# Attention of seven head pairs in 64-row tiles of TensorE

## The diff under test

In the first seven groups every matmul of the attention now contracts 64 rows. A weighted sum over 128 keys becomes two matmuls, one per row tile, whose partial sums go to two banks (4 and 5); VectorE adds the two before it normalises (`add_row_sums`, `normalize_rows`). A projection piece is made by both row tiles into one bank: the upper row tile does its share in one phase (four quarters, one or two per tile step), the lower row tile adds its share in the next phase, while the upper one is at the next piece in the other bank (6 and 7). That leaves two score buffers (banks 0-1 and 2-3) for these groups. The order goes by tile and not by batch: scores of tile t+1, one or two projection quarters, weighted sums of tile t-2 (t-3 for the first tile of a slot). The last group keeps the old form.

```diff
-UNITS_BY_BATCH = [min(2 * NPIECE, -(-2 * NPIECE * (b + 1) // BATCHES_PER_GROUP))
-                  for b in range(BATCHES_PER_GROUP)]
+ROW_TILES = (NG - 1) * TILES_PER_GROUP
+ROW_PIECES = (NG - 1) * NPIECE
+FIRST_TILES = [g * TILES_PER_GROUP + j * (j + 1) for g in range(NG - 1) for j in range(NSB)]
+WEIGHTED_AT = {}
+for _t in range(ROW_TILES):
+    WEIGHTED_AT.setdefault(_t + (3 if _t in FIRST_TILES else 2), []).append(_t)
+
+
+def _quarters_by_step():
+
+    made, done = [], 0
+    for g in range(NG - 1):
+        owed = 0
+        for t in range(TILES_PER_GROUP):
+            step = [divmod(done, 4)]
+            done += 1
+            if g * TILES_PER_GROUP + t - 2 in FIRST_TILES:
+                owed += 1
+            if owed and done % 4:
+                step.append(divmod(done, 4))
+                done += 1
+                owed -= 1
+            made.append(step)
+    made.append([(ROW_PIECES, 0), (ROW_PIECES, 1)])
+    made.append([(ROW_PIECES, 2), (ROW_PIECES, 3)])
+    return made
+
+
+QUARTERS_AT = _quarters_by_step()
 
 
...
+def slot_ending(t):
+
+    g, k = divmod(t, TILES_PER_GROUP)
+    if 0 <= g < NG - 1 and k % 2 and k // 2 in SLOT_END:
+        return g, SLOT_END.index(k // 2)
+    return None
+
+
+def score_bank(tile):
+    return 2 * (tile % 2) if tile < ROW_TILES else 2 * (tile % 3)
 
 
...
+        def row_sums(r):
+            return ps[:, 4 + r, 0:260].rearrange("p (s h c) -> p s h c", s=2, h=2)
+
         def piece_bank(g, n):
-            return 5 if g == 0 and n % 2 else 7
+            if g == 0:
+                return 5 if n % 2 else 7
+            return 6 + n % 2
 
 
         @block.sync
...
                             project(0, n, 1)
                     gate_tiles(s - 1)
 
-            def scores(b):
...
+            def score_tile(tile):
+                g, nt = divmod(tile, TILES_PER_GROUP)
+                j, i = SLOT_TILES[nt]
+                half = i == 2 * j + 1
+                q0, nq = (256 * j + 128, 128) if half else (256 * j, 256)
+                for kk in range(2):
+                    kb = 2 * i + kk
+                    for h in range(2):
+                        pr = slice(64 * h, 64 * h + 64)
+                        m = t.matmul(ps[:, score_bank(tile) + h, kk * nq:kk * nq + nq],
+                                     kt[pr, g % 2, kb * 128:(kb + 1) * 128],
+                                     qt[pr, g % 2, q0:q0 + nq], start=True, stop=True,
+                                     tile_position=(64 * h, 0))
+                        if kk == 0 and h == 0:
+                            if tile == ROW_TILES + 2:
+                                m._wait_ge(sum_ok, NSB * (NG - 1))
+                            elif tile >= ROW_TILES + 3:
+                                m._wait_ge(exp_ok, tile - 2)
+                            elif tile >= 2:
+                                m._wait_ge(exp_ok, tile - 1)
+                m.then_inc(qk_ok, 1)
+
+            def piece_quarter(q, r, quarter):
+
+                g, n = 1 + q // NPIECE, q % NPIECE
+                kind, p = PIECES_NEXT[n]
+                bank = ps[:, piece_bank(g, n), :]
+                rows = slice(64 * r, 64 * r + 64)
+                if kind == "v":
+                    tok = (4 * p + quarter) * 128
+                    for dc in range(DC):
+                        yield t.matmul(bank[:, quarter * 128:(quarter + 1) * 128],
+                                       xatt[rows, dc, tok:tok + 128],
+                                       wsl[rows, g % 2, 2, dc, :],
+                                       start=(r == 0 and quarter == 0 and dc == 0),
+                                       stop=(r == 1 and dc == DC - 1),
+                                       tile_position=(64 * r, 0), skip_group_check=True)
+                else:
+                    for dc in (2 * quarter, 2 * quarter + 1):
+                        if kind == "k":
+                            w = wsl[rows, g % 2, 1, dc, :]
+                            rhs = xatt[rows, dc, p * 512:(p + 1) * 512]
+                        else:
+                            w = wsl[rows, g % 2, 0, dc, :]
+                            rhs = own_cols(xatt[rows, dc, :], 2 * p, 2)
+                        yield t.matmul(bank, w, rhs, start=(r == 0 and dc == 0),
+                                       stop=(r == 1 and dc == DC - 1),
+                                       tile_position=(64 * r, 0), skip_group_check=True)
+
+            def project_rows(phase, quarter):
+
+                upper = phase < ROW_PIECES
+                lower = phase >= 1
+                if quarter == 0 and upper:
+                    if phase % NPIECE == 0:
+                        t.wait_ge(w_cv, WINDEX[("w", 1 + phase // NPIECE, 2)] + 1)
+                    t.wait_ge(proj_ev, NPIECE + max(phase - 1, 0))
+                a = piece_quarter(phase, 0, quarter) if upper else None
+                b = piece_quarter(phase - 1, 1, quarter) if lower else None
+                small = [PIECES_NEXT[x % NPIECE][0] == "v" for x in (phase, phase - 1)]
+                rounds = 8 if (small[0] or not upper) and (small[1] or not lower) else 2
+                each = [8 // rounds if x else 2 // min(rounds, 2) for x in small]
+                up = low = None
+                for k in range(rounds):
+                    for _ in range(each[0] if upper else 0):
+                        up = next(a)
+                    for n in range(each[1] if lower else 0):
+                        low = next(b)
+                        if quarter == 0 and k == 0 and n == 0:
+                            low._wait_ge(upper_ok, phase)
+                if upper and quarter == 3:
+                    up.then_inc(upper_ok, 1)
+                if lower and quarter == 3:
+                    low.then_inc(proj_ok, 1)
+
+            def weighted_rows(tile):
+                g, nt = divmod(tile, TILES_PER_GROUP)
+                j, i = SLOT_TILES[nt]
+                slot = NSB * g + j
+                if i == 0:
+                    if g:
+                        t.wait_ge(proj_ev, NPIECE * g + NKQ + j + 1)
+                    elif j == 0:
+                        t.wait_ge(ones_ok, 1)
+                    if slot >= 1:
+                        t.wait_ge(sum_ok, slot)
+                if i >= 2 * j:
+                    t.wait_ge(mask_ok, 2 * slot + (i - 2 * j) + 1)
+                else:
+                    t.wait_ge(exp_ok, tile + 1)
+                half = i == 2 * j + 1
+                nq = 128 if half else 256
+                for kk in range(2):
+                    kb = 2 * i + kk
+                    for s in ((1,) if half else (0, 1)):
                         for h in range(2):
+                            c0 = 512 * h + kk * nq + (0 if half else 128 * s)
+                            for r in range(2):
+                                rows = slice(64 * r, 64 * r + 64)
+                                m = t.matmul(row_sums(r)[:, s, h, :],
+                                             pt[rows, tile % 6, c0:c0 + 128],
+                                             vg[rows, g % 2, kb, 65 * h:65 * h + 65],
+                                             start=(kb == 0 and s == 0 and h == 0),
+                                             stop=(kb == 4 * j + 1 + 2 * s),
+                                             tile_position=(64 * r, 0),
+                                             skip_group_check=True)
+                m.then_inc(pv_ok, 1)
 
...
+            t.wait_ge(proj_ev, NPIECE)
+            t.wait_ge(gate_exp, 1)
+            score_tile(0)
+            for step in range(ROW_TILES):
+                g = (step + 1) // TILES_PER_GROUP
+                if (step + 1) % TILES_PER_GROUP == 0:
+                    t.wait_ge(proj_ev, NPIECE * g + NKQ)
+                score_tile(step + 1)
+                for phase, quarter in QUARTERS_AT[step]:
+                    project_rows(phase, quarter)
+                for tile in WEIGHTED_AT.get(step, ()):
+                    weighted_rows(tile)
+            score_tile(ROW_TILES + 1)
+            for step in (ROW_TILES, ROW_TILES + 1):
+                for phase, quarter in QUARTERS_AT[step]:
+                    project_rows(phase, quarter)
+                for tile in WEIGHTED_AT[step]:
+                    weighted_rows(tile)
+
...
+            def add_row_sums(g, j, chain):
+                slot = NSB * g + j
+                v.wait_ge(pv_ok, TILES_PER_GROUP * g + 2 * SLOT_END[j] + 2)
+                dst = sums[:, slot % 2, :]
+                v.tensor_copy(dst, ps[:, 4, 0:260]).then_inc(dve_chain, 1)
+                v.wait_ge(dve_chain, chain + 1)
+                v.tensor_tensor(dst, dst, ps[:, 5, 0:260], ALU.add).then_inc(sum_ok, 1)
+                return chain + 1
+
+            def normalize_rows(g, j, chain):
+                slot = NSB * g + j
+                v.wait_ge(sum_ok, slot + 1)
+                if slot >= 4:
+                    wait_slot(v, slot - 4)
```

(81 more changed lines are left out.)

## The computation

```python
x = x + layernorm(attn(layernorm(x)))        # 16 heads of 64, causal
x = x + layernorm(ffn(layernorm(x)))         # 3072 hidden, int8-valued weights
# attn:
x = rmsnorm(x, norm_w)
q, k, v = x @ Wq, *split(x @ Wkv)
a = softmax(causal(q @ k.T * 64 ** -0.5)) @ v
out = (sigmoid(x @ Wg) * a) @ Wout
# ffn:
h = silu(x @ w_gate.T / 127) * (x @ w_up.T / 127);  y = h @ w_down.T / 127
```

## Where the time went without the edit

| | us |
|---|---|
| median of 3 runs | 1285.22 |
| profiled execution: span of its slowest core (core 4) | 1298.3 |
| spans of its 8 cores | 1274.1 to 1298.3 |
| TensorE matmuls busy, core 4 | 1222.6 (94%) |
| TensorE weight loads busy | 720.5 (55%) |
| ScalarE busy | 668.8 (52%) |
| VectorE busy | 465.5 (36%) |
| chain that ended last: share of TensorE | 86% |
| 320 to 400 us: TensorE, ScalarE busy | 78.79 and 68.85 of 80 |

### Profiler output for the unedited kernel

One profiled execution on the slowest core, in us unless ns is written; L12 is line 12 of the kernel. 1 busy time (PEld: TensorE's weight loads), 2 busy tenths in 40 slices (PEclk: granted clock), 3 DMA queues, 4 the chain that ended last, 5 costly groups with the idle time before them and its releaser, 6 DMA issues.

```text
span 1298.3 us, 31193 instructions; the slowest of 8 cores (1274.1 to 1298.3 us)
## 1 busy us (share of the span) xinstructions
PE 1222.6 (94%) x12544; PEld 720.5 (55%) x12544; DVE 465.5 (36%) x933; ACT 668.8 (52%) x764; POOL 258.6 (20%) x320
## 2 busy tenths in 40 slices
PE   2889999999999999999969898999999999999997
PEld 1664585776857667685745453444444444444443
DVE  5864224343333423333325655622211221122222
ACT  4665777888888888888856550111111111112111
POOL 2022212213121311320006487600000100010001
PEclk9777889999999999999979998999999999999999
DMA  8763443544445453541031225941344044314401
GB/s 265 216 205 108 152 151 97 188 132 155 152 133 176 140 183 121 175 153 28 9 104 38 72 83 153 319 147 49 130 146 146 36 145 160 114 49 162 149 31 65
DMA packets 70813, 170.03 MB, mean 131 GB/s; under 512 B 24208, under 2 KB 24464, under 8 KB 70672
## 3 DMA queue, kind: packets, MB, share of 16 engines
q1 hardware_dynamic: 70672, 168.04, 40.3%
HBM read 136.55 MB, written 27.26 MB: 126 GB/s over the span
## 4 chain that ended last, share of the span: by engine, by line
PE 86%; DVE 5%; POOL 3%; DMA 2%; issue 2%; SPq 1%; ACT 1%; DVEq 0%; POOLq 0%; ACTq 0%
PE ps L709 25%; PE ps L540 14%; PE ps L731 12%; PE ps L584 10%; PE ps L615 10%; PE ps L530 9%; PE ps L625 3%; DVE bst_sb L816 1%; POOL x L457 1%; DMA xt<-x 1%; DMA oall<-on 1%; PE ps L694 1%; PE ps L510 1%; DVE bsr L911 1%; PE ps L635 0%
## 5 line engine op out<-in xcount | busy, mean ns | idle before, releaser
L774 ACT ACTIVATE pt<-ps 128x1024 bf16<-128x1024 f32 x576 | 529.2, 974 | 132.8 <-PE ps L584 123.7
L709 PE MATMUL ps<-x2t,gu 128*128 128x512 bf16 x1536 | 334.4, 379 | 0.4 <-DVE x2t L931 0.4
L709 PEld LDWEIGHTS ps<-x2t,gu 128*128 128x128 bf16 x1536 | 149.5, 98 | 178.9 <-issue 0.5
L793 ACT ACTIVATE sil<-ps 128x512 bf16<-128x512 f32 x96 | 57.3, 597 | 301.1 <-PE ps L709 301.1
L540 PE MATMUL ps<-xatt,wsl 128*128 128x512 bf16 x768 | 204.9, 399 | 4.9 <-DVE kt L839 3.9
L615 PEld LDWEIGHTS ps<-vg,pt 128*128 128x128 bf16 x4352 | 170.4, 98 | 62.8 <-issue 35.2
L615 PE MATMUL ps<-vg,pt 128*128 128x65 bf16 x4352 | 186.9, 195 | 10.5 <-DVE on L903 8.1
L584 PE MATMUL ps<-qt,kt 64*128 64x256 bf16 (+1 forms) x2304 | 173.9, 271 | 2.5 <-ACT gates_sb L762 1.9
L731 PE MATMUL ps<-wd,hT 128*128 128x512 bf16 x720 | 156.1, 379 | 0.0
L987 DVE TENSOR_TENSOR hT<-sil,ps 128x512 bf16<-128x512 bf16 x96 | 66.0, 687 | 250.1 <-ACT sil L793 250.1
L530 PE MATMUL ps<-wsl,xatt 128*128 128x128 bf16 x2048 | 138.8, 224 | 0.3 <-DVE vg L845 0.2
(11 more groups left out here) (56 smaller groups left out, 626.6 us busy)
## 6 DMA issues: line engine op xcount, KB each, us to landing
gu<-gub SPq DMA_DIRECT2D x96, 512.0 KB, 3.5
xt<-x SPq DMA_DIRECT2D x32, 512.0 KB, 6.8
stage<-wqkv SPq DMA_DIRECT2D x24, 512.0 KB, 5.0
stage<-wgate SPq DMA_DIRECT2D x24, 512.0 KB, 6.2
stage<-wup SPq DMA_DIRECT2D x24, 512.0 KB, 6.5
gub<-wbf SPq DMA_DIRECT2D x48, 256.0 KB, 5.8
stage<-wdown SPq DMA_DIRECT2D x24, 512.0 KB, 5.9
rowbuf<-x SPq DMA_DIRECT2D x16, 512.0 KB, 4.2
```

The lines of the kernel that those rows point to most:

```text
L709: m = t.matmul(ps[:, 2 * (n % 2) + w, :], gu[:, n % 4, w, dc, :], x2t[:, c, dc, :], start=(dc == 0), stop=(dc == DC - 1))
L774: a.activation(out=dst, in_=src, func=AF.Exp, scale=0.125)._wait_ge(qk_ok, tile + 1).then_inc(exp_ok, 1)
L793: a.activation(out=sil[:, n % 2, :], in_=ps[:, 2 * (n % 2), :], func=AF.Silu, scale=DEQ).then_inc(silu_ok, 1)
```

## Timing with the edit

Run time went up by 8.5%.

The changed kernel takes 1393.01 us (median) against 1284.01 us for the kernel before on the same chip: a ratio of 1.0845, with a 95% interval of 1.0822 to 1.0868, so about 109 us slower. The prediction was 1240 us.

A forecast was written before the change was run, and what follows sets the result against it. TensorE set the pace at 1.074 us per tile; after the change it would nearly equal ScalarE's 0.93 us, plus 0.05 us coupling, about 0.985 us. Saving 504 times 0.089 us, about 45 us, gives 1240 us, range 1224 to 1305 us.

The forecast's parts named there:

- The tile's own work on TensorE: In the attention tiles, TensorE needs 0.86 us per tile for columns plus some 0.04 us for small matmuls.
- Removing the alternation of 128-row and 64-row work: On TensorE in the head pairs, about 0.15 us per tile goes where both forms alternate; the change removes the alternation.
- The two row tiles load weights side by side: Condition for the saving of about 45 us on TensorE; four 64-row loads in 0.11 us were cited for it.
- the rival named for a slower kernel: Row tiles' loads queue, 31.8 ns per small matmul: 86 against 77 us per head pair, 1345 us; slower by over 2%: 0.25.
- Its milder form: Loads come every 26 ns, as in the gate train, giving about 1305 us; no chance of its own.
- A share of waits.: Unsized part of TensorE's time per tile, added to 0.86 us for columns and some 0.04 us for small matmuls.
- VectorE's new additions stay off the path: VectorE's new additions cost no time on the path, because a slot's first tile comes a step later.
- The doubled instructions: The change doubles the instructions and keeps the streamed columns; some 0.04 us per tile was added for small matmuls' spacing.
- ScalarE near its limit, two score buffers: ScalarE's 0.93 us per tile becomes nearly equal to TensorE's time; two score buffers add 0.05 us of coupling.

## Looking back

### Why the prediction was wrong

The forecast was 45 us faster; measured were 109 us slower. The cause is that TensorE now stands still for 117 to 126 us per core in the seven head pairs that the diff touches, against 4 to 14 us before. The main part is the pause at the start of nearly every projection phase. A projection piece (512 columns for the next head pair) is written by the upper row tile, the upper 64 rows of TensorE's array, in one phase and by the lower one in the next, so it holds one of two PSUM banks for two phases. When the upper row tile is to begin the next piece, its bank is that of the piece that ended a moment ago, and TensorE waits for VectorE's 0.69 us copy. Those waits sum to 77.2 us on the profiled core, where the kernel before had 0.4 us of such waits. With 1/8 of each copy (0.22 us) for six of the seven head pairs these pauses shrank from 73-80 to 26-33 us per core; with whole pieces in 128 rows, which hold a bank for one phase, to 8-11 us. The second part, 49.6 us on that core, is TensorE waiting for its own instructions.

- **The tile's own work on TensorE, predicted at 0.86 to 0.90 us.** Right: a tile passes in 0.90 us between pauses. What is left of the seven head pairs in the run with small copies and little traffic, without its pauses, is about 1.0 us per tile, where 0.985 us was forecast (0.93 and 0.05 make 0.98 us, a matter of under 3 us in all).
- **Removing the alternation of 128-row and 64-row work saves 0.15 us per tile.** Right in kind, too large in size. In the kernel before, a change between the two forms adds 96 or 97 ns between the starts of two matmuls (medians): 128 instead of 32 ns from weighted sums to scores, 202 instead of 105 ns from scores to a projection, and nothing from a projection to weighted sums, both in 128 rows. Two changes in two tiles are 0.10 us per tile; most of the rest of the 0.15 us is the spacing of the small matmuls, which the forecast added back as 0.04 us. Between pauses a tile fell from 1.005 to 0.90 us, near the net of 0.11 us. With the projections alone put back to 128 rows the kernel took about 1321 us, two tiles with one projection half took 2.05 us again (2.01 us before), and the first weighted sum came 312 ns after the last projection matmul instead of 216 ns. The Trainium skill, TensorEngine Tiling (Array Packing), Key Properties, says that changing the tiling mode drains TensorE; this trace agrees.
- **The two row tiles load weights side by side.** Right: 16 small matmuls in 0.25 us. So the rival named for a slower kernel, loads queueing one behind the other, did not happen, though its 1345 us stood nearer to the outcome. Its milder form, a load every 26 ns for about 1305 us, does not come out of its own sum: 1600 small matmuls at 26 ns and 35 us of scores and other projections make 76.6 us per head pair, no more than the 77 us of before, so about 1280 us. The loads it was read from also ran at a granted clock of 0.81. So no price stood under the upper end of the range.
- **"A share of waits."** This is the step that failed. About 0.05 us of coupling per tile was added to ScalarE's 0.93 us; TensorE's pauses came to 0.25 us per tile (77.2 + 49.6 us over 504 tiles). The forecast asked whether VectorE's new additions stay off the path. Mostly they do: 103 of 138 copies of pieces began about 0.12 us after their piece was done, and the rest, held up by masks and by the normalising after the additions, account for 18 us at most. It did not follow how long a piece holds its bank.
- **The doubled instructions were taken as free.** They were not: pauses inside trains, with no semaphore to wait for, take 44-51 us per core against 1-7 us before. Nearly all of them (260 of 262 over 0.25 us) end 1.2 to 1.75 us after a packet of 256 of TensorE's instructions has come in; 116 such packets come instead of 67. With TensorE's program unchanged and the data of the feed-forward weights cut, these pauses fell to 12-18 us and the kernel to about 1346 us.
- **ScalarE near its limit, two score buffers.** Not reached: in 180 to 600 us ScalarE was busy for 300.9 us (278.9 + 22.0) of 420 us, against 363.7 us before.

Neither kind of pause is the loss by itself. Shorter copies alone gave back 30 us, less traffic alone 47 us, both together 90 us. That fits a TensorE that uses up its instructions sooner when it waits less at phase starts: with short copies alone the pauses inside trains grew from 44-51 to 56-62 us. The account closes roughly: the head pairs grew by about 105 us per core, pauses by about 115 us, and the rest of the work shrank by the 10 us between. The granted clock took part of the gain: after, each core stood for 31-47 us at the lower level (1.2 GHz), before, for at most 7 us. On the 8 cores 75 of 80 such stretches began within 1.5 us of the end of a pause of over 1 us, and with less traffic they fell to 3-21 us per core along with the pauses, so part of that run's 47 us is the clock. That the pauses bring the clock down was not tried by itself.

What stays open: no run removes both kinds of pause wholly, so the time of this form without any is only worked out (about 1.0 us per tile), not measured. Why an instruction packet comes late is argued from the data beside it; when TensorE asked for it, the trace does not show.

### What to carry to other kernels

When work is skewed so that two units share one accumulation bank in turn, count how many phases a bank is held and how long its copy takes: with as many banks as phases held, every next piece waits for a copy, however idle the copying engine is, and only work that needs neither bank hides part of it (here all but 0.49 us of the usual one). When a rewrite doubles an engine's instructions for the same work, price their fetch too: look in the trace of before for how often instruction packets come (here one for every 256 matmuls and loads) and what fills the DMA engines beside them. And read the waits of before only for the dependences that stay: a new order has new ones.

### What the runs showed of the hardware that was not expected

- 64-row weighted matmuls of 65 columns, alternating between the two row tiles, came every 15.8 ns on average, twice the rate of the 128-row train (31.8 ns).
- Each change between 128-row and 64-row matmuls added 96 to 97 ns between two starts, in either direction; a change of matmul that kept the form added nothing.
- TensorE stopped in the middle of trains for up to 4.5 us, with no semaphore in between, and went on 1.2 to 1.75 us after a 16 KB instruction packet had ended. It happened at about 3 of 10 packets (262 pauses over 0.25 us to 927 packets on 8 cores), and 37 MB less data beside the same packets took the pauses from 44-51 to 12-18 us.
- VectorE's copy of 128x64 took 0.22 us and that of 128x512 0.69 us, so cutting it to one eighth left a third.
